# Computing each token's attention value once, through device memory, in an eight-core convolution-attention kernel

**Profile.** The page is one execution under the profiler, slowest core; times in us unless marked ns, Lnnn a source line. Parts: engine busy times, 40 slices in busy tenths (PEclk is TensorE's granted clock), DMA queues, the critical chain, the costliest instruction groups (busy, mean ns, idle before and its releaser), DMA issues.

```text
span 116.9 us, 3985 instructions; the slowest of 8 cores (116.5 to 116.9 us)
## 1 busy us (share of the span) xinstructions
PE 104.6 (89%) x1613; PEld 85.4 (73%) x1613; DVE 73.0 (62%) x181; ACT 64.4 (55%) x133; POOL 44.1 (38%) x53
## 2 busy tenths in 40 slices
PE   6999999797899985999979999799995999899980
PEld 6898767587688864867867887476984789579960
DVE  0445660635769769364855669696855678976870
ACT  0163859276653653667475669609064443795851
POOL 7009499503030456211203059021305005767840
PEclk9999999999999999999999999999999999999998
DMA  3752001424420033000331043203020000000033
GB/s 80 172 126 87 0 6 42 138 58 93 112 61 6 13 97 101 0 6 0 89 109 39 22 115 106 51 7 92 13 80 0 0 11 0 0 0 8 0 135 135
DMA packets 10164, 6.45 MB, mean 55 GB/s; under 512 B 1337, under 2 KB 9913, under 8 KB 10146
## 3 DMA queue, kind: packets, MB, share of 16 engines
q1 hardware_dynamic: 10002, 6.00, 19.1%
q10 hardware_dynamic: 144, 0.20, 0.6%
HBM read 1.36 MB, written 0.79 MB: 18 GB/s over the span
## 4 chain that ended last, share of the span: by engine, by line
PE 68%; ACT 9%; DVE 8%; issue 6%; DMA 4%; DVEq 2%; SPq 1%; POOL 0%; ACTq 0%
PE qt_ps L467 8%; PE v_ps L478 8%; PE pt_ps L615 6%; PE scan_ps L601 5%; PE op_ps L526 5%; PE op_ps L502 5%; PE score_ps L457 5%; PE job_ps L547 5%; PE pt_ps L489 4%; DMA v_sb<-v_tok 4%; PE score_ps L601 4%; PE qt_ps L601 2%; PE scan_ps L547 2%; ACT v_tok L746 2%; PE qt_ps L512 2%
## 5 line engine op out<-in xcount | busy, mean ns | idle before, releaser
L1131 POOL TENSOR_TENSOR probs<-probs,mx 128x480 f32<-128x480 f32 (+1 forms) x17 | 16.0, 943 | 49.2 <-DVE mx L903 49.2
L897 DVE TENSOR_TENSOR probs<-score_ps,fixed_in 128x480 f32<-128x480 f32 (+1 forms) x17 | 10.6, 623 | 9.4 <-PE score_ps L457 9.4
L737 ACT ACTIVATE q_sb<-qt_ps 128x256 f32<-128x256 f32 x16 | 6.2, 387 | 16.4 <-PE qt_ps L467 16.4
L467 PE MATMUL qt_ps<-xp,weights 99*128 99x128 f32 x64 | 12.0, 310 | 2.5 <-ACT ot_sb L761 2.5
L478 PE MATMUL v_ps<-weights,xw 99*120 99x256 f32 (+1 forms) x48 | 12.5, 384 | 0.1
L746 ACT ACTIVATE v_tok<-v_ps 120x512 f32<-120x512 f32 (+1 forms) x12 | 7.1, 595 | 9.1 <-PE v_ps L478 6.5
L467 PEld LDWEIGHTS qt_ps<-xp,weights 99*128 99x128 f32 x64 | 9.0, 189 | 4.3 <-ACT ot_sb L761 3.1
L502 PE MATMUL op_ps<-v_sb,pt_sb 128*32 128x66 f32 x480 | 10.1, 223 | 1.5 <-issue 0.8
L903 DVE TENSOR_REDUCE mx<-probs 128x8 f32<-128x480 f32 (+1 forms) x17 | 10.6, 622 | 0.5
L502 PEld LDWEIGHTS op_ps<-v_sb,pt_sb 128*32 128x32 f32 x480 | 7.7, 108 | 4.4 <-issue 3.5
L457 PE MATMUL score_ps<-k_bd,q_sb 64*32 64x120 f32 x512 | 10.6, 270 | 0.0
(11 more groups left out here) (138 smaller groups left out, 211.7 us busy)
## 6 DMA issues: line engine op xcount, KB each, us to landing
v_sb<-v_tok SPq DMA_DIRECT2D x24, 123.8 KB, 2.6
out<-by_token SPq DMA_DIRECT2D x4, 192.0 KB, 2.0
v_sb<-v_tok SPq DMA_DIRECT2D x8, 82.5 KB
by_token<-in_x SPq DMA_DIRECT2D x1, 384.0 KB, 3.8
v_sb<-v_tok SPq DMA_DIRECT2D x8, 41.2 KB
weights<-in_weights SPq DMA_DIRECT2D x1, 297.0 KB
by_token<-in_x ACTq DMA_DIRECT2D x1, 192.0 KB, 3.2
by_token<-in_x SPq DMA_DIRECT2D x1, 192.0 KB, 3.9
```

What stands on the lines that cost most here:

```text
L467: done = nc.tensor.matmul(dst, wq[:, P * hg:P * hg + P], src, start=True, stop=True)
L897: nc.vector.tensor_tensor(by_bank(probs[:, s % 2, heads_of(g), 0:NK], g), scores_of(g), by_bank(mask[:, heads_of(g)], g), ALU.add)\
L1131: nc.gpsimd.tensor_tensor(scores, scores, mx[:, s % 2, heads_of(g)].unsqueeze(2).broadcast_to(list(scores.shape)), ALU.subtract)\
```

**Timings so far.**

| what | value |
|---|---|
| time, median of 3 | 118.69 us |
| the profiled execution: its own time | 118.46 us |
| its span, slowest core (range over cores) | 116.9 us (116.5 to 116.9) |
| granted TensorE clock, mean by core | 0.992 to 0.997 |
| busy: TensorE matmul, VectorE, ScalarE, GpSimd | 104.6, 73.0, 64.4, 44.1 us |
| TensorE busy in 14 to 30, 30 to 60, 60 to 90 us | 14.49, 27.55, 27.01 us |
| value products: 48 instructions | 12.5 us |
| copies of values, of windows (ScalarE) | 12 of 595 ns, 6 of 620 ns (median) |
| data moved by DMA | 6.45 MB, 10,164 packets |
| loads of `v_sb` | 40 issues, on SyncE's queue |

**Computes.**

```python
def _L0_conv_ref(x, Wq, bq, Wk, bk, Wv, bv, Wo, bo):     # x: (16, 32, 32, 96), 8 heads of 32
    kv_in = _local_window_kv(x, KS)                      # zero pad, 3 x 3 patches, and offsets
    q = jnp.einsum('bxyc,chd->bxyhd', x, Wq) + bq
    k = jnp.einsum('bxykc,chd->bxykhd', kv_in, Wk) + bk
    v = jnp.einsum('bxykc,chd->bxykhd', kv_in, Wv) + bv
    scale = np.float32(1.0 / np.sqrt(KEY_DIM))
    attn = jax.nn.softmax(jnp.einsum('bxyhd,bxykhd->bxyhk', q, k) * scale, axis=-1)
    o = jnp.einsum('bxyhk,bxykhd->bxyhd', attn, v)
    return jnp.einsum('bxyhd,hdc->bxyc', o, Wo) + bo

x = x + _L0_conv_ref(_gn(x), ...)       # _gn: group norm, 32 groups
x = x + _L1_conv_ref(_gn(x), ...)       # h = h @ A + Bv * x_t; y = Cv * h + (Dv + res) * x_t, four directions
return x
```

**Modification.** Values are now made once for each token: a pair `m` is two strips of the image itself, made by eight products of one image row (32 tokens) each, four rows to the 128 partitions of PSUM. The padding tokens, whose values depend on position alone, are made once by four products and kept in `v_edge`. SyncE's queue stores both to a scratch in device memory, `v_windows`, laid out by strip, column and row (a strip's neighbours get its rim rows as well), and loads each strip's windows from there. A strip's keys are thus ordered column first, and so are the scores and the mask. The copies of windows are gone. Pairs fall into slots 0, 0, 2, 4, 7, 8, 10 and 12. ScalarE's copy of `ot_sb` for strip s-2 moves from the start of slot s+1 to slot s; two key jobs, one piece of the scan of the first image and parts of slot 12 and of the last slot change their place.

```diff
@@ -89,10 +89,9 @@
     K_ROWS = [[(0, 6), (6, 8), (14, 10), (24, 10)], [(0, 10), (10, 12), (22, 12)]]
     VALUE_BUFS = 3
 
-    V_ROWS, V_PAIRS = [(0, 12), (12, 24), (24, HP)], NB // 2
-    V_KEYS = KC * max(r1 - r0 for r0, r1 in V_ROWS)
-    WIN_SLOTS = [-1, 0, 3, 7, 8, 10]
-    V_SLOTS = [0, 1, 1, 2, 4, 5, 7, 8, 9, 10, 11, 12]
+    V_PAIRS = STRIPS // 2
+    V_SLOTS = [0, 0, 2, 4, 7, 8, 10, 12]
+    V_STORES = 4
     EPS, SCALE = 1e-5, float(depth) ** -0.5
     PADS = 2
     assert B == 2 and STRIPS == 8 and H == W
...
@@ -107,8 +106,8 @@
     JOBS |= {(0, "early"): ("K", 0, 1, 0), (0, "mid"): ("K", 0, 1, 1), (1, "mid"): ("K", 0, 2, 0), (2, "early"): ("K", 0, 2, 1),
              (2, "end"): ("XT", 1, 0), (3, "early"): ("XT", 1, 1), (3, "late"): ("K", 0, 3, 0), (4, "early"): ("K", 0, 3, 1),
              (5, "mid"): ("G1", 1), (7, "early"): ("K", 1, 0, 0), (7, "mid"): ("K", 1, 0, 1),
-             (8, "early"): ("K", 1, 1, 0), (8, "mid"): ("K", 1, 1, 1), (10, "early"): ("K", 1, 2, 0), (10, "mid"): ("K", 1, 2, 1),
-             (11, "early"): ("G2", 0)}
+             (8, "early"): ("K", 1, 1, 0), (9, "early"): ("K", 1, 1, 1), (10, "early"): ("K", 1, 2, 0),
+             (11, "early"): ("G2", 0), (11, "mid"): ("K", 1, 2, 1)}
     ORDER = sorted(JOBS, key=lambda at: (at[0], PLACES.index(at[1]) if at[0] >= 0 else at[1]))
 
     def drained_by_act(job):
...
@@ -139,7 +138,8 @@
         ident = fixed_in[:, 0:P]
         members = sb("members", [C, MEMBERS, C])
         parity = sb("parity", [P, 2])
-        mask = fixed_in[:, P:P + NK].unsqueeze(1).broadcast_to([P, heads, NK])
+        by_column = sb("by_column", [P, NK])
+        mask = by_column[:, :].unsqueeze(1).broadcast_to([P, heads, NK])
         weights = sb("weights", [CA, 3, heads * depth])
         wk, wq, wv = (weights[:, n, :] for n in range(3))
         wo = sb("wo", [P, 2, C])
...
@@ -165,10 +165,11 @@
         stats1 = sb("stats1", [C, 2, 6])
         gn1 = sb("gn1", [C, 4])
 
-        xw = sb("xw", [CA, 2, NB, V_KEYS])
         q_sb = sb("q_sb", [P, 2, 2, QC])
         DS = depth + 1
-        v_tok = sb("v_tok", [P, 2, NB, 2, HG, DS])
+        v_tok = sb("v_tok", [P, 2, 2, 2, HG, DS])
+        v_edge = sb("v_edge", [2 * W + HP, 2, 2, HG, DS])
+        v_windows = nc.dram_tensor("v_windows", (B, STRIPS, WP, KR, 2 * HG * DS), f32, kind="Internal").ap()
         v_sb = sb("v_sb", [P, VALUE_BUFS, NB, 2, HG, DS])
         mx = sb("mx", [P, 2, heads])
         rsum = sb("rsum", [P, 2, heads])
...
@@ -300,18 +304,13 @@
             n = K_ROWS[i][part][1]
             return bank[:, 0:n * WP].rearrange("p (r w) -> p r w", w=WP)
 
-        def value_parts(s):
-
-            i, n = divmod(s, STRIPS)
-            parts = [(len(V_ROWS) * i + g, max(r0, BR * n), min(r1, BR * n + KR)) for g, (r0, r1) in enumerate(V_ROWS)]
-            return [p for p in parts if p[1] < p[2]]
+        def stored_pairs(i, n):
+
+            return range(V_PAIRS * i + max(n - 1, 0) // 2, V_PAIRS * i + min(n + 1, STRIPS - 1) // 2 + 1)
 
         def loads_of(s):
 
-            return 16 * sum(2 * len(value_parts(n)) for n in range(s % VALUE_BUFS, s + 1, VALUE_BUFS))
-
-        def groups_at(slot):
-            return [g for g in range(len(WIN_SLOTS)) if WIN_SLOTS[g] == slot]
+            return 16 * 2 * (s // VALUE_BUFS + 1)
 
         def pairs_at(slot):
             return [m for m in range(len(V_SLOTS)) if V_SLOTS[m] == slot]
...
@@ -353,7 +352,7 @@
         PIECES = [scan_pieces(CHUNKS, CHUNK, [(0, 4), (4, 8)], False), scan_pieces(CHUNKS, CHUNK, SCAN_GROUPS, True)]
 
         SCAN_FROM = SLOTS - 4
-        SCAN_AT = [(SCAN_FROM, 3)] + [(s, k) for s in (SLOTS - 3, SLOTS - 2) for k in range(4)]
+        SCAN_AT = [(SCAN_FROM, 4)] + [(SLOTS - 3, k) for k in range(1, 4)] + [(SLOTS - 2, k) for k in range(4)] + [(LAST, 2)]
         TAIL_PIECES = range(len(SCAN_AT), len(PIECES[0]))
         NORM2_SLOT = STRIPS + 2
...
@@ -415,20 +414,50 @@
             sp.dma_start(by_token[:, 1, :], x_v[1]).then_inc(x_loaded, 16)
             sp.dma_start(xp[C:CA, 1, :], ins["pos_k"]).then_inc(pos_in[1], 16)
 
+            def store_values(m):
+
+                i, t = m // V_PAIRS, 2 * (m % V_PAIRS)
+                sp.wait_ge(v_ready, m + 1)
+                tokens = v_tok[:, m % 2].rearrange("k t e j d -> k t (e j d)")
+                for n in range(2):
+                    sp.dma_start(v_windows[i, t + n, 1:1 + W, 1:1 + BR, :].rearrange("c r n -> r c n"), tokens[:, n]).then_inc(v_stored[m % 2], 16)
+                above, below = slice(max(t - 1, 0), t + 1), slice(t + 1, min(t + 3, STRIPS))
+                sp.dma_start(v_windows[i, above, 1:1 + W, KR - 1, :].rearrange("n c x -> c n x"), tokens[0:W, above.start + 1 - t:2]).then_inc(v_stored[m % 2], 16)
+                sp.dma_start(v_windows[i, below, 1:1 + W, 0, :].rearrange("n c x -> c n x"), tokens[P - W:P, 0:below.stop - t - 1]).then_inc(v_stored[m % 2], 16)
+
+            def store_edges(i):
+
+                sp.wait_ge(edge_ready, 2)
+                edge = v_edge[:, :].rearrange("k t e j d -> k t (e j d)")
+                sp.dma_start(v_windows[i, 0, 1:1 + W, 0, :], edge[0:W, 0]).then_inc(edges_stored[i], 16)
+                sp.dma_start(v_windows[i, STRIPS - 1, 1:1 + W, KR - 1, :], edge[W:2 * W, 0]).then_inc(edges_stored[i], 16)
+                for column, k0, side in ((0, 2 * W, 0), (WP - 1, 0, 1)):
+                    sp.dma_start(v_windows[i, :, column, 1:1 + BR, :], edge[k0 + 1:k0 + 1 + H, side]).then_inc(edges_stored[i], 16)
+                    sp.dma_start(v_windows[i, :, column, 0, :], edge[k0:k0 + H:BR, side]).then_inc(edges_stored[i], 16)
+                    sp.dma_start(v_windows[i, :, column, KR - 1, :], edge[k0 + BR + 1:k0 + HP:BR, side]).then_inc(edges_stored[i], 16)
+
             def load_values(s):
 
+                i, n = divmod(s, STRIPS)
                 after(sp, pv_done, s - VALUE_BUFS + 1)
-                for g, r0, r1 in value_parts(s):
-                    sp.wait_ge(v_ready, V_PAIRS * (g + 1))
-                    n, first = divmod(s, STRIPS)[1], V_ROWS[g % len(V_ROWS)][0]
-                    dst, src = KC * (r0 - BR * n), KC * (r0 - first)
-                    for e in range(2):
-                        sp.dma_start(v_sb[KPAD * e + dst:KPAD * e + dst + KC * (r1 - r0), s % VALUE_BUFS, :, e].rearrange("k b j d -> k b (j d)"),
-                                     v_tok[src:src + KC * (r1 - r0), g % 2, :, e].rearrange("k b j d -> k b (j d)")).then_inc(v_loaded[s % VALUE_BUFS], 16)
-
+                sp.wait_ge(edges_stored[i], 16 * 8)
+                for m in stored_pairs(i, n):
+                    sp.wait_ge(v_stored[m % 2], 16 * V_STORES * (m // 2 + 1))
+                first = v_windows[i, n, 0:1, 0:1, 0:1]
+                for e in range(2):
+                    keys = bass.AP(tensor=first.tensor, offset=first.offset + HG * DS * e, ap=[[2 * HG * DS, NK], [BC * KR * 2 * HG * DS, NB], [1, HG * DS]])
+                    sp.dma_start(v_sb[KPAD * e:KPAD * e + NK, s % VALUE_BUFS, :, e].rearrange("k b j d -> k b (j d)"), keys).then_inc(v_loaded[s % VALUE_BUFS], 16)
+
+            sp.wait_ge(ones_made, 2)
+            store_edges(0)
+            store_values(0)
             sp.wait_ge(values_zeroed, 1)
-            sp.wait_ge(ones_made, 1)
             for s in range(SLOTS):
+                if s == 2:
+                    store_edges(1)
+                for m in range(1, len(V_SLOTS)):
+                    if s == min(n for n in range(SLOTS) if m in stored_pairs(*divmod(n, STRIPS))):
+                        store_values(m)
                 load_values(s)
             for i in range(2):
                 for u in range(2):
...
@@ -453,30 +482,43 @@
                             keys = k_bd[part, i, hg].rearrange("p h (r w) -> p h r w", w=WP)
                             keys = keys[:, :, BR * n:BR * n + KR, BC * b:BC * b + KC]
                             dst = score_banks[r][NQ * b:NQ * b + NQ, 2 * KPAD * hg:2 * KPAD * (hg + 1)]
-                            dst = by_head(dst)[:, :, 0:NK].rearrange("p h (r w) -> p h r w", w=KC)
-                            done = nc.tensor.matmul(dst, q_sb[part, s % 2, hg, NQ * b:NQ * b + NQ], keys, start=True, stop=True)
+                            dst = by_head(dst)[:, :, 0:NK].rearrange("p h (w r) -> p h w r", r=KR)
+                            done = nc.tensor.matmul(dst, q_sb[part, s % 2, hg, NQ * b:NQ * b + NQ], keys.rearrange("p h r w -> p h w r"), start=True, stop=True)
                 done.then_inc(scored, 1)
 
             def queries(s):
                 i, n = divmod(s, STRIPS)
                 after(pe, ot_ready, s - 3)
                 pe.wait_ge(xp_ready, 2 * i + (1 if n < 2 else 2))
+                if n == 0:
+                    pe.wait_ge(pos_in[i], 16)
+                    pe.wait_ge(borders_zeroed, i + 1)
                 src = xp_img[i][:, 1 + BR * n:1 + BR * n + BR, 1:W + 1].rearrange("p r (b c) -> p b r c", c=BC)
                 for hg in range(2):
```

(86 more changed lines are left out.)

**Predicted.** The prediction took TensorE to bound the sixteen strips. To 118.7 us it added 5.1 for the later fourth weighted sum and took off 6.0 given back: 117.8 us, range 115.2 to 121.6.

**Outcome.** New time over old: 1.117, so slower.

The changed kernel takes 132.76 us, the median of 4 runs (131.74 to 132.88), against 118.68 us before: 1.117 times the time, 95% interval 1.111 to 1.123. That is 14.1 us more, where 0.9 us less was forecast and 121.6 us was the top of the range. The profiled execution took 132.72 us, with a span of 130.9 us on its slowest core. The times further down leave out one run, of 130.96 us, in which the cores of one half of the chip were over 1% slower than the others, at a lower clock.

What follows compares the result with a forecast made beforehand.

Steps and rivals of the forecast that it cites:

- this mechanism: SyncE's queue, in order up to the fourth strip's weighted sum: its start moves from 35.79 to 40.9 us, plus 5.1 us.
- landings of stores waited for: Ahead of the fourth weighted sum: three times a store's landing at 2.0 us each.
- sixteen edge stores: Issues ahead of the fourth weighted sum, at about 0.36 us each as small transfers: 5.8 us.
- twelve value stores: Issues ahead of the fourth weighted sum, put at 0.5 us each, between a small transfer and a load: 6.0 us.
- eight loads: Issues of strips' loads ahead of the fourth weighted sum, at 0.86 us each: 6.9 us.
- the last load's landing: Last wait before the fourth weighted sum can start: 2.6 us.
- the start: Where the count up to the fourth weighted sum begins: edge values copied at about 13.6 us, an estimate.
- The scores' new column order is free: Scores on TensorE: their new column order was taken to cost no time.
- the 6.0 us forecast: Time given back: 2.6 us for products, 1.5 for queries, 1.3 for projections, 0.6 at the second image's first strip.
- The waits for ScalarE's copy of `ot_sb`: Queries' waits, up to 2.5 us: the copy is issued one strip earlier, of which 1.5 us was taken as gain.
- those of projections: Projections' waits of 2.1 us: 1.3 us of them given back.
- The other side: Value stores issue as slowly as loads and land later: first strips stall 8 us or more, near 121.5 us; slower 0.40.

**Why the prediction was wrong.**

**The main cause is the way through device memory.** Without the stores, and with loads that read the input in device memory as soon as the values were made, the changed kernel took 120.86 instead of 132.76 us: 11.9 of the 14.1 us. The loads for the first four strips stand in one queue behind stores and behind their landing, TensorE takes its work in order and idles, and after the long waits it runs at 1.2 GHz instead of 2.4 (granted clock 0.50 from 28 to 34 and from 49 to 55.5 us, where a pair of value products takes 1.94 instead of 1.07 us). By the fifth weighted sum the whole loss was there: it began at 55.5 us, before at 40.4, and without the round trip at 42.2. After it, what the scores' new order costs and what the change gives back about cancel.

**The prediction had this mechanism but sized it at 5.1 us.** It added issue times and landings up to the fourth weighted sum and got 40.9 us; the sum began at 48.68, 12.9 us later than before. Term by term, from the trace: landings of stores waited for, 6.0 us forecast, 3.96 + 3.72 + 4.11 = 11.8 measured; sixteen edge stores, 5.8 forecast at 0.36 us each, 5.1 + 4.9 = 10.1 measured; twelve value stores, 6.0 and 6.2; eight loads, 6.9 and 4.1; the last load's landing, 2.6 and 2.85; the start, 13.6 and 13.4. The landing was taken from output stores of another shape (2.0 us), and the issue of an edge store from a small, plain transfer, while its column form has one more dimension and took 0.66 us. The lower clock was no term at all. It is most of what makes the fifth sum 15.1 us late when the fourth is 12.9 late: on a core of the same execution that kept the full clock after a wait of 1.75 us the fifth sum followed the fourth after 4.24 us, on the slowest core after 6.85.

**The landing was long because of the order in which a store walks its target.** The large stores had rows outermost, 4 of them. With the 32 columns outermost, and nothing else changed, the kernel took 127.24 us, 5.5 less, the waits for landings fell from 29.3 to 12.3 us over the eight pairs, and the busy share of the DMA engines rose from 0.20 to 0.27 up to 0.53. The Trainium skill, "DMA: Bandwidth & Descriptors", section "Why a DMA increments its semaphore by 16 and not by 1", has a copy issued on such a queue run on as many engines, at most 16, as divide the slowest dimension of both sides. By that rule 4 rows give four engines of sixteen, a share of 0.25, and 32 columns all sixteen; the traces agree, with 0.20 to 0.27 of the engines busy against 0.53, well above that share. Which engines moved the bytes was not looked at, and that writes to neighbouring addresses land sooner is a rival that no run rules out: the order is shown to be the cause, the number of engines is not. The remaining 6.4 us above the kernel without a round trip are the first wait and the slow clock after it: with the edge stores of the second image issued later too, the first weighted sum began 4.9 us later than without a round trip (27.26 and 22.36 us), the second 7.8 us later, and so it stayed up to the last; the ends, where an output lands sooner, narrow that. Issuing the second image's eight edge stores later brought nothing more (127.33 us), although they took 4.9 us of the queue: with short landings the third weighted sum waited at most 0.3 us on seven of the eight cores even behind them.

**"The scores' new column order is free" was wrong.** With the order changed alone in the kernel before, a score instruction took 396 instead of 270 ns, 1.03 instead of 0.58 us for a strip. Results are written in unbroken runs either way; what changed is that keys are read with a step of 34 numbers, 136 bytes, where runs of ten neighbours were read. The Trainium skill, "Advanced Engine Details and Errata", section "Memory Cachelines", says that accesses which find another 16-byte line each time are penalised in the on-chip memory; both traces with the column order agree, at 1.47 times the duration. At the lower clock the two orders nearly meet: with a granted clock of 0.50 a strip's scores by columns took 1.12 us, at full clock 1.10, while those by rows took 1.05 and 0.65, so by columns it is not TensorE's clock that sets the time. What this costs depends on what else waits: 6.2 us when nothing else holds TensorE (120.86 against 114.65 us without the round trip), 4.15 us in the kernel before (122.55, one run, against 118.4), 2.35 us inside the changed kernel (132.76 against 130.41), where the early strips wait for values anyway. So the two costs do not add: taking both away gains 18.1 us, one by one 11.9 and 2.35.

**The gain was there, but smaller than the 6.0 us forecast.** With the round trip and the column order both gone the kernel took 114.65 us, 3.8 us or 3.3% under the kernel before; at the last weighted sum it was 5.3 us ahead, and its last output then landed about 1 us later, for a reason that was not looked at. The waits for ScalarE's copy of `ot_sb` went from 2.5 us to none, where 1.5 was counted, those of projections gave back 0.8 of 2.1 us where 1.3 was counted, and the wait of 0.6 us ahead of the second image's first sum is gone. In the chain of waits a pair of products of single rows stood with 1.00 us, not 0.88, and the edges' products with 1.17 us: 8 x 1.00 + 1.17 = 9.2 us against 12 x 0.88 = 10.6. By busy time the value products fell from 12.5 to 9.8 us.

**The other side was named, but too near.** The prediction saw slow stores as the way to a slower kernel and put it at 121.5 us; that took a first stall of 8 us and left out both the lower clock and the scores. From the kernel without either cost, 114.65 us, the path to 132.76 is 6.2 us for the scores and 11.9 for the round trip on top of them.

**What to carry to other kernels.**

When a change puts a store and a load between a producer and an in-order consumer, count every issue and landing on that queue up to the first use, with durations of transfers of the same shape, and ask whether the consumer's wait will also lower its clock. Try a store with the longer dimension outermost: 32 columns in place of 4 rows gained 5.5 us here. When a layout is changed for one reader, price the other readers: here the cheaper layout for the loads made TensorE's products over the keys half again as long.

**What the runs showed of the hardware.**

- A store of 128 pieces of 1,056 bytes kept 0.20 to 0.27 of the DMA engines busy with 4 rows outermost and 0.53 with 32 columns outermost; a pair's stores were waited for 3.7 and 1.5 us, on average, after the last issue.
- A float32 product of 64 x 120 read with a step of 136 bytes took 396 ns an instruction, in runs of ten numbers 270 ns, both among others that overlap it. At a granted clock of 0.50 a strip's 32 such instructions took 1.12 us with the step, at full clock 1.10; in runs 1.05 and 0.65.
- An issue on SyncE's queue took 0.53 us for 128 tokens in a two-level target and 0.66 us for the 32 tokens of an edge column, spread over eight strips.
- After waits of 4.8 to 5.6 us, and after one of 2.1 us, TensorE's granted clock was 0.50 for about 6 us, although it was busy throughout; after waits of 1.75 us on two other cores it stayed at 1.00, and after waits of 1.5 and 1.7 us on two more it fell later in the same stretch. What decides between them no run shows.
